# Attention with a softmax over rows and columns, on eight cores: the shift of the exponentials taken from the row sum instead of a row maximum

### What does this kernel compute?

```python
xn = layernorm(x)                                  # x: 4 x 2048 x 2048
w = (xn @ W.T).reshape(B, T, 16, 128).transpose(0, 2, 1, 3)
q, k, v = rms_norm(w, g1), rms_norm(w, g2), rms_norm(w, g3)
att = einsum('bhid,bhjd->bhij', q, k) / sqrt(128)
score = softmax(att, axis=-1) + softmax(att, axis=-2)
s = einsum('bhij,bhjd->bihd', score, v).reshape(B, T, C) @ W
f = (silu(xn @ w_gate * s_gate) * (xn @ w_up * s_up)) @ w_down * s_down
out = x + s * silu(f)
```

### What does the change do?

The 16 row maxima of a head and the waits on them are gone. After the head's last small exponential, ScalarE takes the logarithm of the row sums `S1`; VectorE subtracts it from the shift that was used and clamps the difference at zero, and that is the next head's `nMu`. Both VectorE operations stand ahead of the scaling `vv2` in VectorE's order. The clamp that stood at the start of a head is gone from there; the first exponential of a head waits instead for the previous head's last reading of `S1`. The memory of `nMu`, not of `nM`, is set to zero at the start.

```diff
             else:
-                ws_ += [("S", prev_exp15), ("V", prev_vm15)]
+                ws_ += [("S", prev_exp15)]
...
-        A("V", lambda v: v.tensor_scalar_min(nMu[:, :], nM[:, :], 0.0), 1)
-        vnmu = M("V")
         vq = M("V")
...
-                war = ([("S", exp_done[rb - 2]), ("V", vm_marks[rb - 2])]
-                       if rb >= 2 else [])
+                war = [("S", exp_done[rb - 2])] if rb >= 2 else []
...
-                    war = [("S", exp_done[6]), ("S", exp_done[7]),
-                           ("V", vm_marks[6]), ("V", vm_marks[7])]
+                    war = [("S", exp_done[6]), ("S", exp_done[7])]
...
-                    war = [("S", exp_done[rb - 2]), ("V", vm_marks[rb - 2])]
+                    war = [("S", exp_done[rb - 2])]
...
-              [("T", ta)] + ([("T", prev_y2T), ("V", vnmu)] if rb == 0 else []))
+              [("T", ta)] + ([("T", prev_y2T), ("V", prev_s1war)] if rb == 0
+                             else []))
...
-            A("V", lambda v, rb=rb, pofs=pofs: v.reduce_max(
-                nM[:, rb:rb + 1], PS[:, pofs:pofs + 512], axis=AX.X,
-                negate=True), 1, [("S", exp_done[rb])])
-            vm_marks[rb] = M("V")
...
         A("S", lambda s: s.activation(eNg[:, :], nMu[:, :], AF.Exp, bias=0.0, scale=1.0), 1)
         seng = M("S")
+        A("S", lambda s: s.activation(nM[:, :], S1[:, :], AF.Ln,
+                                      bias=0.0, scale=1.0), 1)
+        sln = M("S")
+        A("V", lambda v: v.tensor_sub(nM[:, :], nMu[:, :], nM[:, :]), 1,
+          [("S", sln)])
+        A("V", lambda v: v.tensor_scalar_min(nMu[:, :], nM[:, :], 0.0), 1)
         def csfn(t, h=h):
...
         A("V", lambda v: v.tensor_add(Sc[:, 8:16], S1[:, 8:16], S2[:, 8:16]), 1)
+        s1war = M("V")
```

More of the change, by code:

```diff
@@ L159, in build @@
     A("G", lambda g: g.memset(lnst[:, :], 0.0), 1, lane="g")
-    A("G", lambda g: g.memset(nM[:, :], 0.0), 1, lane="g")
+    A("G", lambda g: g.memset(nMu[:, :], 0.0), 1, lane="g")
     A("Y", lambda y: y.dma_start(out=gv[:, 0:1], in_=g1_in.ap()), 16, lane="Yi")
@@ L324, in build @@
     prev_exp15 = 0
-    prev_vm15 = 0
+    prev_s1war = 0
     prev_scY1 = 0
@@ L353, in build @@
           1, [("S", trv[0]), ("S", trv[1])])
-        A("V", lambda v: v.tensor_scalar_min(nMu[:, :], nM[:, :], 0.0), 1)
-        vnmu = M("V")
         vq = M("V")
         exp_done = [0] * 16
-        vm_marks = [0] * 16
         for rb in range(16):
@@ L372, in build @@
                 if rb == 8:
-                    war = [("S", exp_done[6]), ("S", exp_done[7]),
-                           ("V", vm_marks[6]), ("V", vm_marks[7])]
+                    war = [("S", exp_done[6]), ("S", exp_done[7])]
                 elif rb == 9:
                     war = [("S", exp_done[7]), ("V", prev_fbcV), ("T", prev_y2T),
-                           ("S", trv[1]), ("V", vm_marks[7])]
+                           ("S", trv[1])]
                 else:
-                    war = [("S", exp_done[rb - 2]), ("V", vm_marks[rb - 2])]
+                    war = [("S", exp_done[rb - 2])]
             def afn(t, h=h, rb=rb, pofs=pofs, width=width):
@@ L401, in build @@
             exp_done[rb] = M("S")
-            A("V", lambda v, rb=rb, pofs=pofs: v.reduce_max(
-                nM[:, rb:rb + 1], PS[:, pofs:pofs + 512], axis=AX.X,
-                negate=True), 1, [("S", exp_done[rb])])
-            vm_marks[rb] = M("V")
-            if rb == 15:
-                vm15 = vm_marks[rb]
         sexp_all = M("S")
@@ L508, in build @@
         prev_exp15 = exp_done[15]
-        prev_vm15 = vm15
+        prev_s1war = s1war
         if debug and h == 0:
```

### What does the profiler show before the change?

How to read it: one execution, slowest core, us unless ns; L and a number is a source line. 1 busy time by engine, 2 the same in 40 slices (tenths; PEclk the granted TensorE clock), 3 DMA queues, 4 the chain that set the end, 5 groups by cost and what they waited for, 6 DMA issues and landing times.

```text
span 3443.9 us, 30452 instructions; the slowest of 8 cores (3381.6 to 3443.9 us)
## 1 busy us (share of the span) xinstructions
PE 2548.4 (74%) x11176; PEld 1035.2 (30%) x11176; DVE 739.6 (21%) x1411; ACT 818.4 (24%) x1290; POOL 138.2 (4%) x222
## 2 busy tenths in 40 slices
PE   2787866666666566658899999665659999966565
PEld 0333322122122122113344444222224444422222
DVE  0222223333334334321122221001012222200101
ACT  2545543553553553520010100000000101000000
POOL 0000000000000000000000000110100000011010
PEclk9877767667667667658899999998989999989897
DMA  7111000000000000032334442555553333255554
GB/s 160 37 49 37 13 1 1 1 1 1 1 1 1 1 0 1 1 63 61 122 149 162 162 163 107 174 171 198 180 213 154 147 147 147 98 208 177 197 176 145
DMA packets 56307, 329.21 MB, mean 96 GB/s; under 512 B 4961, under 2 KB 4961, under 8 KB 43873
## 3 DMA queue, kind: packets, MB, share of 16 engines
q0 software_dynamic: 48384, 285.23, 23.9%
q1 hardware_dynamic: 7778, 42.05, 3.4%
HBM read 197.24 MB, written 12.58 MB: 61 GB/s over the span
## 4 chain that ended last, share of the span: by engine, by line
PE 52%; DMA 24%; ACT 11%; DVE 7%; issue 6%; ACTq 0%; DVEq 0%; POOLq 0%; POOL 0%; PEldq 0%; SPq 0%
DMA wdb<-wd_in 20%; PE PS L617 13%; PE PS L623 13%; PE PS L265 8%; ACT Ei L391 5%; PE PS L383 5%; PE PS L442 4%; PE PS L494 3%; PE PS L544 3%; DVE nM L402 3%; ACT escr L397 2%; DMA whT<-wt_in 2%; DVE vv L432 1%; ACT rnT L348 1%; PE PS L682 1%
## 5 line engine op out<-in xcount | busy, mean ns | idle before, releaser
L682 PE MATMUL PS<-wdb,fuse 128*128 128x512 bf16 x2048 | 537.3, 423 | 282.2 <-DMA wdb<-wd_in 258.0
L383 PE MATMUL PS<-rnT,rnTq 128*128 128x512 bf16 x768 | 339.0, 582 | 265.6 <-DVE nM L402 228.4
L617 PE MATMUL PS<-xnT_lo,wgb 128*128 128x512 bf16 x2048 | 467.8, 382 | 23.3 <-DVE outs_t L713 19.1
L623 PE MATMUL PS<-xnT_lo,wub 128*128 128x512 bf16 x2048 | 462.9, 379 | 0.0
L682 PEld LDWEIGHTS PS<-wdb,fuse 128*128 128x128 bf16 x2048 | 209.3, 106 | 610.1 <-issue 441.7
L391 ACT ACTIVATE Ei<-PS,nMu 128x1024 bf16<-128x1024 f32 x256 | 285.3, 1115 | 160.0 <-PE PS L383 147.7
L617 PEld LDWEIGHTS PS<-xnT_lo,wgb 128*128 128x128 bf16 x2048 | 201.5, 98 | 270.1 <-issue 31.7
L636 ACT ACTIVATE guscr<-PS,sgv 128x512 f32<-128x512 f32 x128 | 88.0, 687 | 797.3 <-PE PS L623 797.3
L402 DVE TENSOR_REDUCE nM<-PS 128x1 f32<-128x512 f32 x256 | 177.1, 692 | 452.0 <-ACT escr L397 307.0
L623 PEld LDWEIGHTS PS<-xnT_lo,wub 128*128 128x128 bf16 x2048 | 200.4, 98 | 241.7
L641 DVE TENSOR_SCALAR guscr<-PS,suv 128x512 f32<-128x512 f32 x128 | 96.1, 751 | 698.3 <-ACT guscr L636 698.3
(11 more groups left out here) (88 smaller groups left out, 1321.5 us busy)
## 6 DMA issues: line engine op xcount, KB each, us to landing
wdb<-wd_in POOLq DMA_DIRECT2D x128, 1024.0 KB, 5.4
wgb<-wg_in POOLq DMA_DIRECT2D x32, 2048.0 KB, 7.8
wub<-wu_in POOLq DMA_DIRECT2D x32, 2048.0 KB, 12.3
x_t<-x_in SPq DMA_DIRECT2D x16, 1024.0 KB, 5.0
whT<-wt_in POOLq DMA_DIRECT2D x8, 1024.0 KB, 16.0
xr_t<-x_in SPq DMA_DIRECT2D x8, 1024.0 KB, 6.9
out<-outs_t SPq DMA_DIRECT2D x8, 1024.0 KB, 3.9
ws_lo<-ws_in POOLq DMA_DIRECT2D x4, 1024.0 KB, 12.5
```

The costliest lines, as they stand in the source:

```text
L383: last = t.matmul(PS[:, pofs + 512 * n: pofs + 512 * (n + 1)], rnTq[:, 128 * rb:128 * (rb + 1)], rnT[:, 512 * n:512 * (n + 1)], start=True ...
L617: last = t.matmul(PS[:, pg:pg + 512], wgb[wbi][:, k, 128 * ib:128 * (ib + 1)], xnT_lo[:, k, 512 * sp:512 * (sp + 1)], start=(k == 0), stop ...
L623: last = t.matmul(PS[:, pu:pu + 512], wub[wbi][:, k, 128 * ib:128 * (ib + 1)], xnT_lo[:, k, 512 * sp:512 * (sp + 1)], start=(k == 0), stop ...
L682: last = t.matmul(PS[:, pofs + 512 * n:pofs + 512 * (n + 1)], fuse[:, ic, 256 * tp + 128 * tb2:256 * tp + 128 * (tb2 + 1)], wdb[wbi][:, u, ...
```

### How fast was the old version?

| | |
|---|---|
| time, median of 2 runs | 3464.58 us (3438.82 and 3490.35) |
| profiled execution, its own time | 3445.55 us |
| its span on the slowest core (core 3) | 3443.9 us |
| spans of the 8 cores | 3381.6 to 3443.9 us |
| busy on core 3: TensorE, ScalarE, VectorE | 2548.4, 818.4, 739.6 us |
| row maxima (L402): number, busy, mean | 256, 177.1 us, 692 ns |
| TensorE idle ahead of the score matmuls (L383) | 265.6 us, of that 228.4 us ended by L402 |
| ScalarE idle ahead of the exponentials (L391) | 160.0 us, of that 147.7 us ended by L383 |
| activation table loads on ScalarE up to 1420 us | 1, 1.283 us |
| granted TensorE clock from 520 to 1400 us | 0.65 to 0.72 of full speed |

### What did the forecast say?

The prediction expected ScalarE to become the limit of the heads' exponential loop: 4.4 us saved less 1.3 us added per head, net 3.1 us, over 16 heads 50 us or 1.4%, giving 3412 us, range 3372 to 3452 us.

### Faster or slower?

Change in run time: -2.1%.

The changed kernel takes 3379.12 us in the median of 11 runs (from 3364.56 us), the kernel before 3465.89 us in the median of 10 runs beside it. The ratio is 0.9788, with a 95% interval of 0.9748 to 0.9828: 2.1% faster, which is 73 us of 3465.89, between 60 and 87 us by the interval; whether it is more or less than 2% stays open. (Runs in which one half of the chip ran at a clearly lower clock are in the medians but not in the ratios, here and in the experiments, so a ratio isn't that of the two medians.) The profiled execution took 3379.99 us, its span on the slowest core (core 3) is 3378.3 us, and the spans of the cores are 3339.4 to 3378.3 us.

The account below looks back on a forecast made before the run.

Parts of the forecast that it names:

- The loop: Each head's 24 exponentials in attention: without the reductions ScalarE becomes the limit, saving 4.4 us per head with the head's start.
- the ninth block's wait: ScalarE's 3.02 us stall in a head's exponential loop: about 0.85 us comes off, 2.2 us stay.
- The logarithm, subtraction and clamp ahead of the first scaling: After a head's last small exponential: scaling of the values and the first product start later, adding 1.3 us per head.
- The net of 3.1 us per head: Attention heads: saving less added time, over 16 heads 50 us or 1.4%.
- No table load: ScalarE in the heads: alternating logarithms and exponentials bring no table load; the profile has one up to 1420 us.
- The way to slower: First product's 32 matmuls at 0.5 us, not 0.28: 7 us more per head, ending near 3525 us; slower by over 2%: 0.05.

Follow-up runs that it names:

- second trace: Changed kernel and kernel before each run again without edit, with a trace: 3353.98 us in the changed kernel's traced execution, spans of 3387.3 to 3408.7 us for the kernel before.
- first traces: Traces from the first comparison of both kernels: changed kernel's profiled execution 3379.99 us, kernel before with spans of 3381.6 to 3443.9 us.

### Why was the prediction right?

The kernel was forecast 50 us or 1.4% faster, at 3412 us with a range of 3372 to 3452 us; it took 3379.12 us, 2.1% less than before by the ratio of 0.9788 (0.9748 to 0.9828). Direction and mechanism were right, the size was short: a gain of 50 us lies below the 60 to 87 us of the interval, and the forecast gave 0.65 to a change within 2% and 0.30 to a gain of over 2%, both of which the interval contains. (50 us off the 3464.58 us of the kernel before would be 3415 us; for the other 3 us the prediction names no term.)

The main cause is the wait that the row maxima put into the round trip of the score buffers. With the maxima and their waits put back, and the new shift computed behind both scalings of the values, the kernel was as slow as before, ratio 1.0016 (0.9985 to 1.0048), and a head took 52.4 / 15 = 3.5 us longer than with the same late shift and no maxima. With the same number of maxima on VectorE, 686 ns each, but read from SBUF where no score buffer waits for them, nothing came back: 921.7 us for 15 heads against 921.9 without any. The 176 us of work that VectorE did there were free; only that the buffers waited for it cost time.

Point by point:

- The loop was to give 4.4 us per head, by ScalarE becoming its limit. ScalarE's idle time ahead of the exponentials fell from 159.1 to 86.1 us on core 5 (in a second trace of either kernel), 73.0 us or 4.6 us per head. The term that could most easily have been missed, the ninth block's wait that stays since its buffer spans both earlier ones, was forecast at 2.2 us and measured 2.16 us (3.02 us before).
- The logarithm, subtraction and clamp ahead of the first scaling were to cost 1.3 us per head. TensorE's idle time before the first product grew from 22.8 to 41.7 us, 1.2 us per head. The gap is as forecast, but it is not all lost time: with the subtraction and the clamp moved behind both scalings the gap was 22.8 us again, and 15 heads still took 921.2 us against 921.9, since the two products were busy for 15.4 us more.
- The net of 3.1 us per head was measured at 50.6 / 15 = 3.4 us; over 16 heads 54 us against the forecast 50.
- What the forecast lacked lies outside the heads. The later stages (gate, up and down products), in which no line was changed and which the forecast put at nothing, took 1742 to 1744 us in every trace without the waits and 1749 to 1752 us in every trace with them; the difference lies in the down products. 54 and 8 us make 62 us, at the lower end of the 60 to 87 us that the interval allows; the other 11 us of the 73 are not explained. What ties the down products to the heads was not tested and stays open.
- No table load was to come for the logarithm, and none did: ScalarE loads a table twice in either kernel, 1.283 us each, at the start and ahead of the gate's activation; the only one up to 1420 us is that at the start. The Trainium skill, "ScalarE: Activation LUTs", section "Table sets: the hidden batching unit", lists one set with both the exponential and the logarithm; the trace agrees.
- The way to slower was that the wider gap before the first product would leave TensorE at its lower clock, 0.5 us for each matmul, 7 us per head. The wider gap did not do that in the changed kernel: in the second traces, on core 5, the first product is busy for 140.9 us in 16 heads against 139.8 before, the second for 113.3 us in both. On core 3 of the first traces both kernels' products are longer, 149.4 and 122.3 us against 143.4 and 116.3 before: in six heads of the changed kernel and two of the kernel before the second product took about 8.57 us and not 7.08, at a granted clock of 0.81 in the one at 774.19 us of the changed kernel. As the kernel before has such heads too, and the second traces of both kernels have none on any core, it is not put down to the change. The concern itself was real, only smaller: with the maxima back and the shift still ahead of the scaling, the products were busy for 151.7 and 130.0 us on core 5, and the kernel was 1.8% slower than before (1.0176, 1.0088 to 1.0265).

### What carries over to other kernels?

Look for the last reader of a ping-pong buffer: an engine that is busy for a fifth of the span can set the pace if its short read stands between the main reader's end and the writer's start, and then it is the wait that has to go, not the work (as many maxima of the same size, read from the exponential's result in SBUF, cost nothing). When a reader is taken away, price the new limit step by step, here the exponential plus its accumulator read, and keep the stall that remains where one buffer spans two. Don't count on a saved microsecond in front of a run of matmuls that begins at the lower clock: read the run's own busy time with it.

### What did the runs show of the hardware that was not expected?

The same 32 matmuls take a different time from head to head and from kernel to kernel. In the kernel with the maxima back and the shift ahead of the scaling, the timeline of core 5 has these products (the first has line 446, the second 499):

```profile
582.90 8.35 PE L446 MATMUL PS<-Ei,vv 128*128 128x512 bf16 x32 [2.60 <-DVE vv L436]
593.84 7.08 PE L499 MATMUL PS<-Ei,vv 128*128 128x512 bf16 x32
648.36 9.74 PE L446 MATMUL PS<-Ei,vv 128*128 128x512 bf16 x32 [2.60 <-DVE vv L436]
660.69 8.72 PE L499 MATMUL PS<-Ei,vv 128*128 128x512 bf16 x32
```

The gap ahead of the first product is 2.60 us in both heads, yet one pair takes 15.43 us and the next 18.46 us. In the second trace of the kernel before, the second product takes 7.08 us in all 16 heads. The granted clock over several heads, from busy times by stretch on core 5 (stretch, us, busy of TensorE, weight loads, VectorE, ScalarE and GpSimd with the number of instructions, then the clock, the share and the GB/s of DMA), is for this kernel:

```profile
600.00:860.00 260.00, 163.53 (x779) 56.38 (x776) 94.25 (x250) 129.18 (x224) 0.00 (x0) 0.65 0.00 1
```

and for the kernel before in its second trace:

```profile
600.00:860.00 260.00, 164.12 (x810) 58.19 (x811) 97.78 (x249) 128.41 (x220) 0.00 (x0) 0.68 0.00 1
```

Both are a mixture of the levels of 1.2 and 2.4 GHz. The slow second product of the rows above shows the two, here in its first 2.3 us and its last 3.4 us:

```profile
660.69:663.00 2.31, 2.31 (x7) 0.86 (x7) 1.96 (x2) 0.00 (x0) 0.00 (x0) 0.50 0.00 0
666.00:669.40 3.40, 3.40 (x19) 1.62 (x18) 0.00 (x0) 0.00 (x0) 0.00 (x0) 1.00 0.00 0
```

It begins at half the clock and ends at the full one; the second product of 7.08 us in the head before it has 1.00 throughout. What decides how many matmuls fall into the slow part was not found. It is not the gap alone, which is 2.60 us in both heads, and not the length of the head alone: with heads of about 61.4 us (the changed kernel) and of about 64.8 us (the kernel before) the second product takes 7.08 us. What it is worth was measured: it took back nearly all of an 18.9 us shorter gap in one kernel and cost 28.6 us in another. The Trainium skill, "TensorE: Matmul & The Clock Gate", Part 1, says that the throttled clock is the default, that activity releases it, and that the number of slow matmuls at a start varies from run to run. These traces agree with the first two: after the gap the first product takes 8.35 to 9.74 us, more than the 7.08 us that the second product takes when it runs fast. What they add is that in a loop of heads the number can hold over many heads: on core 5 the second product took 8.72 to 8.77 us in ten of the 16 heads, eight of them in a row. The 28.6 us are 0.8% of the kernel.
